# Attention by pairs of tiles, added matmuls in TensorE's waits, and other edits to the order of a gated cross-attention block

## The chip, the cores and the metric

One Trainium2 chip, one core of it. The metric is the device time of one execution in microseconds (us), the median over runs. The engines are TensorE (PE; PEld for its weight loads), VectorE (DVE), ScalarE (ACT), GpSimd (POOL) and SyncE (SP), which here issues most DMAs.

## The reference

The input x has 4 batches of 512 rows of 512 numbers (float32). Four residual steps follow each other, each on the layer-normalized x and each with a gate, tanh of a given number:

```python
x = x + tanh(g_xattn[0]) * quantized_expert(layernorm(x), fside, ctx)      # stage a
x = x + tanh(g_ffn[0])   * hadamard_ternary_ffn(layernorm(x), w_up, w_down) # stage b
x = x + tanh(g_xattn[1]) * attention_mix(layernorm(x), ctx, Wq, Wk)         # stage c
x = x + tanh(g_ffn[1])   * moe(layernorm(x), router, 32 experts, shared)    # stage r and after
```

- quantized_expert: for each batch, two int8 SmoothQuant products with silu(gate) * up between them. A product divides the activation columns by s and multiplies the weight columns by s (s from the column maxima of both), then scales every row of both by its maximum over 127, rounds, multiplies the integers and scales back.
- hadamard_ternary_ffn: a Walsh-Hadamard rotation, int8 rows, ternary weights, squared relu, then the same again.
- attention_mix: query and key from ctx, softmax of their product, and the mix of the rows of layernorm(x) transposed with that attention.
- moe: a router picks 4 of 32 experts for each row (256 rows at most for one expert), a shared expert, and a root-mean-square normalization ahead of both.

## The kernel before, in words

The kernel is written for each engine by hand, with semaphores. x lies in SBUF as 16 tiles of 128 rows (four for each batch, `TPB` = 4). Every stage is, for every engine, a Python generator that issues a few instructions and yields. The table `TURNS` gives for every engine the order in which the steps of the generators are issued: "a21 t1" is 21 steps of stage a, then one of t. So an engine works through one fixed list; what it waits for holds up all that stands behind it. The letters are a (first attention), b (feed-forward with ternary weights), c (second attention), r (rows of the last step), s (loading and splitting of the shared expert's weights into float16 high and low parts, 16 pieces of gate and up and 11 pieces of down), t (ternary weights), d (first chunks of the shared expert). While batch b is in stage b, batch b+1 is in stage a and batch b-1 in stage c. After the turns come the shared expert (L1334, L1359), the 32 routed experts (L1381, L1393), and the gathering of their rows.

Stage a, batch 0, has nothing beside it. ScalarE first waits for the gates and takes their tanh (L690 to L694), then normalizes four tiles (L734). TensorE transposes columns (L1038), VectorE takes column maxima (L1445), a root comes from POOL, s is spread over partitions (L1033), VectorE scales both operands (L1463, `scale_columns`) and takes row maxima (L1467, `row_scales`); ScalarE rounds rows by adding a large number (L713), TensorE transposes them (L1071; L1104 in the second product), ScalarE copies the integers (L717, L722), TensorE multiplies (L1085, L1119). Ternary pieces on ScalarE (L701: eight sums of absolute values; L709: four roundings of weights) stand between these.

Stage c, for each batch: projections, energies, softmax, transposed probabilities, then on VectorE statistics of all four tiles (L1431), moments (L1436, L1438), a root on POOL (L650), the shift (L1441); ScalarE normalizes (L899), TensorE transposes (L1293), ScalarE copies (L904, L908), TensorE mixes (L1302, after all four transposes), VectorE adds the mix to x (L1717). Banks 6 and 7 of PSUM serve all of these in turn.

## Time and profile before

| | us |
|---|---|
| median of 3 runs | 1247.81 |
| lowest and highest run | 1244.06, 1250.76 |
| the profiled execution | 1248.44 |
| its span, first to last instruction | 1246.6 |
| PE, DVE, ACT busy in the span | 1113.1, 801.9, 588.3 |
| POOL busy in the span | 165.1 |

The profile is one execution. Busy times are sums over an engine's instructions. The granted clock is that of TensorE, as a share of 2.4 GHz; its mean over the span is 0.948. "SPq" is the time in which SyncE issues a DMA. An idle time stands in brackets with what ended it.

### The profile page before, as it was taken

The numbers are of one execution on the slowest core, as the hardware profiler recorded it, in microseconds if no ns is written. First come the engines' busy times: TensorE is split into PE (matmuls) and PEld (weight loads), VectorE is DVE, ScalarE is ACT, GpSimd is POOL, SyncE is SP. The second block draws the span as 40 slices with busy tenths as digits, with TensorE's granted clock in tenths as the row PEclk, the third lists the DMA queues.
The fourth block names the chain that finished last, engine by engine and source line by source line (L and its number), as shares of the span: only waits on it lengthen the run. The fifth ranks groups of instructions, "written<-read, shape, count | busy, mean of one in ns | idle before, by whom it ended". The sixth has DMA issues, their size and how long they took to land.

```text
span 1246.6 us, 16334 instructions
## 1 busy us (share of the span) xinstructions
PE 1113.1 (89%) x6419; PEld 667.1 (54%) x6436; DVE 801.9 (64%) x1411; ACT 588.3 (47%) x887; POOL 165.1 (13%) x163
## 2 busy tenths in 40 slices
PE   3549889789899787999999999999999999999993
PEld 2325445445454343444444446777778778775441
DVE  4577887988988954532441234676676676773765
ACT  3745765884777753530220223555555555552210
POOL 0000010000000000000057600000000000001776
PEclk8669899899898988999999999999999999999997
DMA  8150140116004207470035572999999999984776
GB/s 327 54 185 18 35 152 18 34 67 254 18 1 139 81 34 193 157 324 1 1 144 207 194 216 72 295 290 309 310 302 302 302 273 283 279 209 163 224 225 206
DMA packets 181388, 215.03 MB, mean 172 GB/s; under 512 B 90816, under 2 KB 126272, under 8 KB 180800
## 3 DMA queue, kind: packets, MB, share of 16 engines
q1 hardware_dynamic: 171072, 180.43, 48.2%
q0 software_dynamic: 10240, 33.56, 8.2%
q8 instruction: 51, 0.84, 0.3%
q14 instruction: 25, 0.20, 0.0%
HBM read 125.62 MB, written 67.37 MB: 155 GB/s over the span
## 4 chain that ended last, share of the span: by engine, by line
PE 68%; DVE 13%; ACT 5%; DMA 5%; DVEq 3%; POOL 3%; issue 2%; SPq 1%; ACTq 0%; POOLq 0%
PE banks L1381 20%; PE banks L1334 13%; PE banks L1393 10%; PE banks L1359 7%; PE banks L1168 4%; PE banks L1302 3%; DMA rows_mem<-expert_rows,small_u 2%; POOL rows_mem L680 2%; PE banks L1143 2%; DVE small L1467 2%; PE banks L1190 2%; PE banks L1038 1%; ACT arena L713 1%; DVE small L1431 1%; DVEq L1466 1%
## 5 line engine op out<-in xcount | busy, mean ns | idle before, releaser
L1381 PE MATMUL banks<-rows_mem,arena 128*128 128x256 f16 (+1 forms) x2304 | 256.8, 273 | 1.0 <-issue 1.0
L1381 PEld LDWEIGHTS banks<-rows_mem,arena 128*128 128x128 f16 (+1 forms) x2304 | 234.4, 106 | 25.7 <-issue 1.2
L1334 PE MATMUL banks<-rowsT_mem,arena 128*128 128x512 f16 x924 | 203.6, 381 | 0.4 <-DVE arena L1771 0.4
L1334 PEld LDWEIGHTS banks<-rowsT_mem,arena 128*128 128x128 f16 x924 | 90.5, 98 | 110.9 <-issue 2.4
L680 POOL DMA_INDIRECT rows_mem<-expert_rows,small_u x64 | 71.8, 1122 | 454.6 <-DMA expert_rows<-arena 435.4
L1393 PE MATMUL banks<-arena 128*128 128x512 f16 (+1 forms) x576 | 129.7, 379 | 0.4 <-DVE arena L1938 0.4
L1359 PE MATMUL banks<-arena 128*128 128x512 f16 x528 | 114.8, 379 | 0.1
L949 ACT ACTIVATE arena<-banks 128x512 f32<-128x512 f32 x44 | 26.2, 595 | 173.8 <-PE banks L1334 173.8
L1006 ACT ACTIVATE arena<-banks 128x256 f32<-128x256 f32 (+1 forms) x96 | 36.7, 382 | 129.4 <-PE banks L1381 127.5
L1393 PEld LDWEIGHTS banks<-arena 128*128 128x128 f16 (+1 forms) x576 | 56.2, 98 | 61.9 <-issue 0.8
L1771 DVE SCALAR_TENSOR_TENSOR arena<-banks,arena 128x512 f32<-128x512 f32 x44 | 30.4, 690 | 90.5 <-ACT arena L949 89.4
L1359 PEld LDWEIGHTS banks<-arena 128*128 128x128 f16 x528 | 51.6, 98 | 62.7 <-DVE arena L1776 0.6
L670 POOL DMA_INDIRECT dispatched_rows<-rows_mem,small_u x64 | 62.5, 977 | 146.6 <-DVE small_u L1886 127.4
L1891 DVE SCALAR_TENSOR_TENSOR arena<-rows_mem,arena 128x1408 f16<-128x1408 f32 (+1 forms) x64 | 80.7, 1283 | 0.6 <-ACT arena L991 0.6
L1924 DVE SCALAR_TENSOR_TENSOR arena<-banks,arena 128x256 f32<-128x256 f32 (+1 forms) x96 | 40.2, 418 | 63.4 <-ACT arena L1006 63.4
L1891 DVE SCALAR_TENSOR_TENSOR arena<-arena 128x1408 f16<-128x1408 f32 (+1 forms) x64 | 80.8, 1283 | 0.0
L1168 PE MATMUL banks<-arena,rowsT_mem 128*128 128x512 f16 x256 | 66.2, 411 | 11.1 <-DVE rowsT_mem L1611 10.8
L1927 DVE TENSOR_TENSOR arena<-arena 128x256 f16<-128x256 f32 (+1 forms) x96 | 40.7, 424 | 46.3 <-ACT arena L1008 46.3
L991 ACT ACTIVATE arena<-arena 128x1408 f16<-128x1408 f32 (+1 forms) x64 | 68.6, 1094 | 1.9 <-DMA arena<-in_L_ffn_w_up_dram 1.9
L1008 ACT ACTIVATE arena<-arena 128x256 f16<-128x256 f32 (+1 forms) x96 | 40.0, 417 | 61.6 <-DVE arena L1924 61.6
L991 ACT ACTIVATE arena<-rows_mem 128x1408 f16<-128x1408 f32 (+1 forms) x64 | 68.5, 1094 | 0.0
L1953 DVE SCALAR_TENSOR_TENSOR X<-rows_mem,small,X 128x512 f32<-128x512 f32 x64 | 48.0, 750 | 20.3 <-DMA rows_mem<-expert_rows,small_u 17.3
(200 smaller groups left out, 1553.4 us busy)
## 6 DMA issues: line engine op xcount, KB each, us to landing
dispatched_rows<-arena SPq DMA_DIRECT2D x4, 4096.0 KB, 15.8
expert_rows<-arena SPq DMA_DIRECT2D x32, 512.0 KB, 5.6
rows_mem<-in_L_ffn_w_gate_dram SPq DMA_DIRECT2D x16, 704.0 KB, 6.5
rows_mem<-in_L_ffn_w_up_dram SPq DMA_DIRECT2D x16, 704.0 KB, 7.7
arena<-in_L_ffn_w_gate_dram SPq DMA_DIRECT2D x16, 704.0 KB, 5.8
...
```

Of the source, the lines that this page charges most:

```text
L670: pool.indirect_dma_start(out=dispatched, out_offset=bass.IndirectOffsetOnAxis(ap=scatter_at[:, c:c + 1], axis=0), in_=XR[:, T, :], in_off ...
L680: pool.indirect_dma_start(out=grow[c % NGR], out_offset=None, in_=expert_out, in_offset=bass.IndirectOffsetOnAxis(ap=gather_at[:, c:c + 1] ...
L991: act.activation(ew16[s][0:pn, 0, c0:c0 + cn], eraw[s][0:pn, c0:c0 + cn], ACT.Copy, scale=WS).then_inc(signal, 1)
L1168: last = pe.matmul(bank[2 + 2 * (t % 2) + h], sq16[:, a, h, k, t * P:(t + 1) * P], had[:, k * D:(k + 1) * D], start=(a == 0 and k == 0), s ...
L1334: last = pe.matmul(bank[gate_bank(b, c) + w], wt[:, wp, j, c * P:(c + 1) * P], XRT[:, b, xp, j, :], start=(n == 0 and j == 0), stop=(n == ...
L1359: last = pe.matmul(bank[t][:, :], hS[:, hp, c, t * P:(t + 1) * P], swd[:, wp, c, :], start=(n == 0 and c == 0), stop=(n == 2 and c == FSC ...
L1381: last = pe.matmul(bank[2 + c][0:fn, w * CAP:(w + 1) * CAP], wt[:, wp, j, f0:f0 + fn], erT[s][:, xp, j, :], start=(n == 0 and j == 0), sto ...
L1393: last = pe.matmul(bank[5 + t][:, :], eh[s][0:fn, hp, c, t * P:(t + 1) * P], ewd[s][0:fn, wp, c, :], start=(n == 0 and c == 0), stop=(n == ...
L1891: dve.scalar_tensor_tensor(ew16[s][0:pn, 1, c0:c0 + cn], eraw[s][0:pn, c0:c0 + cn], WS, ew16[s][0:pn, 0, c0:c0 + cn], ALU.mult, ALU.subtra ...
L1924: dve.scalar_tensor_tensor(esilu[0:fn, c, :], bank[2 + c][0:fn, CAP:2 * CAP], 1.0 / WS, esilu[0:fn, c, :], ALU.mult, ALU.mult).then_inc(e_ ...
L1927: dve.tensor_tensor(eh[s][0:fn, 1, c, :], esilu[0:fn, c, :], eh[s][0:fn, 0, c, :], ALU.subtract).then_inc(e_h, 1)
L1953: dve.scalar_tensor_tensor(xtile(T), grow[c % NGR], choice_w[:, c:c + 1], xtile(T), ALU.mult, ALU.add).then_inc(combined, 1)
```

## The change

- **Pairs of tiles in stage c.** Statistics, moments, root, shift, normalization, transposes and mix go by pairs: VectorE waits for two additions of stage b instead of four (`centre_pair`), TensorE transposes and mixes tiles 0 and 1 before it transposes tiles 2 and 3, which now wait for the mixing additions (`c_done`). In the last batch VectorE does the second pair's statistics ahead of all four mixing additions; in the others the first pair's additions come ahead of the second pair's statistics.
- **Added matmuls.** `keep_clock(n)` issues n matmuls of 128x128 by 128x512 of the constant table into bank 5, whose result nobody reads. They stand in batch 0 alone, ahead of eight waits of TensorE: 20, 5, 6, 20, 14, 10, 18 and 22.
- **Gates.** ScalarE begins with a tanh of a column of the constant table; the four tanh of the gates follow the normalization of batch 0.
- **Row scales.** VectorE takes the row maxima of the normalized rows before it scales the other operand; TensorE waits for that scaling (`q_scaled`) before it overwrites bank 1.
- **Turns.** The order of steps is new on every engine. In it, ScalarE does two of the eight sums of absolute values ahead of stage a's rounding, where there were six, and six ahead of the silu; all 11 down pieces come after stage c on VectorE, between the steps of r and d.

The diff, cut to its core (the strings of `TURNS` by their first and last lines):

```diff
 TURNS = {
     "PE": (
-        "a21 t1 a18 b2 a2 b4 a2 c1 b2 a2 b2 a2 c1 b2 c1 a2 b1 c1 b1 c1 b2 a4 b1 a2 b1 a2 b1 a2 b1 a1 b1 a1 b1 a1 c1 "
...
-        "b2 c1 b4 c2 b4 c2 b6 c2 b6 c1 b1 c1 b4 c1 b1 c1 b3 c8"
+        "a25 t1 a15 b1 a1 b3 a1 b2 a1 c1 a1 b1 a1 b1 a1 b1 a1 b1 a1 c1 a1 b1 c1 b1 c1 b3 a2 b1 a3 b1 a1 b1 a3 b1 a2 "
...
+        "b1 a2 b1 a3 b1 c2 b2 a2 b4 a2 b2 c1 b1 a1 c1 b3 a3 c1 a2 c1 a2 c2 a2 c4 b6 c2 b4 c2 b2 c1 b2 c1 b2 c2 b5 c1 "
+        "b3 c1 b3 c2 b1 c2 b3 c8"
     ),
     "ACT": (
-        "a4 t6 a1 t1 a13 s1 a1 t1 a2 t2 a2 t2 a9 b6 a4 b4 c1 b4 c1 b2 c1 b2 a4 b2 a2 b1 a2 b1 a4 b1 a2 b1 a2 c1 a1 "
...
-        "b1 c8 s11 r2 d1 r1 d1 r2 d1 r2 d1 r1 d2 r4"
+        "a4 t2 a15 s1 a2 t6 a2 t4 a9 b6 a4 b4 c1 b3 c1 b4 a2 b1 a6 b2 a1 b1 a1 b1 a2 b1 a3 b1 a2 c2 a1 b1 a1 b3 c2 "
...
+        "s1 d1 s1 r1 d1 s1 r2 s1 d1 s1 r2 d1 s1 r1 s1 d2 s3 r4"
     ),
     "DVE": (
-        "a20 s1 t1 a2 t1 a2 t1 a1 t1 a3 t1 a1 t1 a3 t3 a6 b3 a1 b1 a6 b6 a2 b1 a3 b3 a1 b1 a2 c1 a3 b4 a1 b7 c1 b1 "
...
-        "c1 s3 c1 s2 c1 s1 r3 s2 r1 r2 d1 r1 d1 r2 d1 r2 d1 r1 d2"
+        "a20 s1 a5 t1 a3 t1 a1 t1 a1 t1 a2 t4 a6 b3 a2 b1 a4 t1 a1 b5 a1 b1 a1 b1 a4 b1 a2 b3 a4 b11 c1 b1 c1 a2 b1 "
...
+        "b1 r1 b1 c4 b2 c7 r2 s1 r2 s1 r2 s1 d1 s1 r1 d1 s1 r2 s1 d1 s1 r2 d1 s1 r1 d2 s3"
     ),
...
-        "a2 c2 a2 c1 a1 r1 a1 c1 r1 s16 r1 s12 r2"
+        "a2 c2 a2 c1 a2 r1 c1 r1 s16 r1 s12 r2"
...
                 for b in range(BATCH):
-                    pool.wait_ge(c_var, b + 1)
-                    pool.tensor_tensor(rstd["c"], veps["c"], mhalf4, ALU.pow).then_inc(c_root, 1)
-                    yield
+                    for u in range(0, TPB, 2):
+                        pool.wait_ge(c_var, 2 * b + u // 2 + 1)
+                        pool.tensor_tensor(rstd["c"][:, u:u + 2], veps["c"][:, u:u + 2], mhalf4[:, u:u + 2],
+                                           ALU.pow).then_inc(c_root, 1)
...
             act.wait_ge(const_in, 16)
-            act.wait_ge(gates_in, 64)
-            act.activation(tg[:, 0:1], gates[:, 0:1], ACT.Tanh)
-            act.activation(tg[:, 2:3], gates[:, 1:2], ACT.Tanh)
-            act.activation(tg[:, 1:2], gates[:, 2:3], ACT.Tanh)
-            act.activation(tg[:, 3:4], gates[:, 3:4], ACT.Tanh).then_inc(tanh_ready, 1)
+            act.activation(tg[:, 0:1], tab[:, 0:1], ACT.Tanh)
+            act.drain()
+
+            def gates_tanh():
+                act.wait_ge(gates_in, 64)
+                act.activation(tg[:, 0:1], gates[:, 0:1], ACT.Tanh)
+                act.activation(tg[:, 2:3], gates[:, 1:2], ACT.Tanh)
+                act.activation(tg[:, 1:2], gates[:, 2:3], ACT.Tanh)
+                act.activation(tg[:, 3:4], gates[:, 3:4], ACT.Tanh).then_inc(tanh_ready, 1)
...
+                        if b == 0 and t == TPB - 1:
+                            gates_tanh()
                         yield
...
-                    act.wait_ge(c_nb, b + 1)
-                    for t in range(TPB):
-                        if t >= 2:
-                            act.wait_ge(c_xnT, TPB * b + t - 1)
-                        act.activation(xnC[:, t % 2, :], xtile(TPB * b + t), ACT.Identity, bias=nb["c"][:, t:t + 1],
-                                       scale=rstd["c"][:, t:t + 1]).then_inc(c_xn, 1)
-                        yield
-                        if t >= 1:
-                            act.wait_ge(c_xnT, TPB * b + t)
-                            act.activation(xnCT[:, :, (t - 1) * P:t * P], bank[6 + (t - 1) % 2].rearrange("p (j t) -> p j t", j=DC),
+                    for u in range(0, TPB, 2):
+                        act.wait_ge(c_nb, 2 * b + u // 2 + 1)
+                        for t in (u, u + 1):
+                            if t >= 2:
+                                act.wait_ge(c_xnT, TPB * b + t - 1)
+                            act.activation(xnC[:, t % 2, :], xtile(TPB * b + t), ACT.Identity, bias=nb["c"][:, t:t + 1],
+                                           scale=rstd["c"][:, t:t + 1]).then_inc(c_xn, 1)
+                            yield
+                        for t in (u, u + 1):
+                            act.wait_ge(c_xnT, TPB * b + t + 1)
+                            act.activation(xnCT[:, :, t * P:(t + 1) * P], bank[6 + t % 2].rearrange("p (j t) -> p j t", j=DC),
                                            ACT.Copy).then_inc(c_xT, 1)
                             yield
-                    act.wait_ge(c_xnT, TPB * (b + 1))
-                    act.activation(xnCT[:, :, (TPB - 1) * P:], bank[6 + (TPB - 1) % 2].rearrange("p (j t) -> p j t", j=DC),
-                                   ACT.Copy).then_inc(c_xT, 1)
...
+            def keep_clock(n):
+                for i in range(n):
+                    pe.matmul(bank[5], tab[:, 0:P // 2].bitcast(BF16), tab[:, 0:2 * P].bitcast(BF16),
+                              start=(i == 0), stop=(i == n - 1))
+
             def stage_a():
                 for b in range(BATCH):
+                    if b == 0:
+                        keep_clock(20)
...
+                    if b == 0:
+                        keep_clock(5)
                     pe.wait_ge(a_xn, TPB * (b + 1))
...
+                    if b == 0:
+                        keep_clock(6)
                     pe.wait_ge(q_s, 2 * b + 1)
                     spread(bank[0], rs_col, DC).then_inc(q_bc, 1)
                     yield
                     spread(bank[1], s_col, DC).then_inc(q_bc, 1)
                     yield
+                    if b == 0:
+                        keep_clock(20)
                     for t in range(2 * TPB):
                         pe.wait_ge(q_magic, 16 * b + t + 1)
+                        if t == 1:
+                            pe.wait_ge(q_scaled, b + 1)
...
+                    if b == 0:
+                        keep_clock(14)
                     pe.wait_ge(a_act, b + 1)
                     for j in range(CC):
                         column(b, j, actA, j)
                         yield
+                    if b == 0:
...
+                    if b == 0:
+                        keep_clock(18)
...
             def rows_in(b, t):
+                if b == 0 and t == 0:
+                    keep_clock(22)
                 pe.wait_ge(b_xn, TPB * b + t + 1)
...
-                    for t in range(TPB):
-                        pe.wait_ge(c_xn, TPB * b + t + 1)
-                        if t < 2:
-                            pe.wait_ge(c_pT, TPB * b + t + 3)
-                        else:
-                            pe.wait_ge(c_xT, TPB * b + t - 1)
-                        for j in range(DC):
-                            last = pe.transpose(bank[6 + t % 2][:, j * P:(j + 1) * P], xnC[:, t % 2, j * P:(j + 1) * P], ident)
-                        last.then_inc(c_xnT, 1)
-                        yield
-                    for t in range(TPB):
-                        if t < 2:
-                            pe.wait_ge(c_xT, TPB * b + t + 3)
-                        else:
-                            pe.wait_ge(c_done, TPB * b + t - 1)
-                        for j in range(DC):
-                            last = pe.matmul(bank[6 + t % 2], xnCT[:, j, t * P:(t + 1) * P], probT[:, j, :],
-                                             start=(j == 0), stop=(j == DC - 1))
-                        last.then_inc(c_mix, 1)
-                        yield
+                    for u in range(0, TPB, 2):
+                        for t in (u, u + 1):
+                            pe.wait_ge(c_xn, TPB * b + t + 1)
+                            if t < 2:
+                                pe.wait_ge(c_pT, TPB * b + t + 3)
+                            else:
+                                pe.wait_ge(c_done, TPB * b + t - 1)
+                            for j in range(DC):
+                                last = pe.transpose(bank[6 + t % 2][:, j * P:(j + 1) * P], xnC[:, t % 2, j * P:(j + 1) * P],
+                                                    ident)
+                            last.then_inc(c_xnT, 1)
+                            yield
+                        for t in (u, u + 1):
+                            pe.wait_ge(c_xT, TPB * b + t + 1)
+                            for j in range(DC):
+                                last = pe.matmul(bank[6 + t % 2], xnCT[:, j, t * P:(t + 1) * P], probT[:, j, :],
+                                                 start=(j == 0), stop=(j == DC - 1))
+                            last.then_inc(c_mix, 1)
+                            yield
...
-                dve.drain()
-                for t in range(TPB):
+            def moments(s, signal, t0=0, t1=TPB):
+                dve.drain()
+                for t in range(t0, t1):
                     dve.bn_aggr(mv[s][:, 2 * t:2 * t + 2], bn[s][:, 6 * t:6 * t + 6])
                 dve.drain()
-                dve.tensor_scalar(veps[s], var_of(s), 1e-5, None, ALU.add).then_inc(signal, 1)
-
-            def shift(s):
-                return dve.scalar_tensor_tensor(nb[s], mean_of(s), -1.0, rstd[s], ALU.mult, ALU.mult)
+                dve.tensor_scalar(veps[s][:, t0:t1], var_of(s)[:, t0:t1], 1e-5, None, ALU.add).then_inc(signal, 1)
+
+            def shift(s, t0=0, t1=TPB):
+                return dve.scalar_tensor_tensor(nb[s][:, t0:t1], mean_of(s)[:, t0:t1], -1.0, rstd[s][:, t0:t1],
+                                                ALU.mult, ALU.mult)
...
                     yield
+                    row_scales(xnA, 0)
+                    yield
                     dve.wait_ge(q_bc, 3 * b + 2)
-                    scale_columns(fs_buf, bank[1], D)
-                    yield
-                    row_scales(xnA, 0)
+                    scale_columns(fs_buf, bank[1], D).then_inc(q_scaled, 1)
                     yield
...
+            def centre_pair(b, u):
+                dve.wait_ge(b_done, TPB * b + u + 2)
+                stats("c", b, u)
+                stats("c", b, u + 1)
+                yield
+                moments("c", c_var, u, u + 2)
+                yield
+                dve.wait_ge(c_root, 2 * b + u // 2 + 1)
+                shift("c", u, u + 2).then_inc(c_nb, 1)
+                yield
+
+            def mixed(b, tiles):
+                for t in tiles:
+                    dve.wait_ge(c_mix, TPB * b + t + 1)
+                    dve.scalar_tensor_tensor(xtile(TPB * b + t), bank[6 + t % 2], tg[:, 2:3], xtile(TPB * b + t),
+                                             ALU.mult, ALU.add).then_inc(c_done, 1)
+                    yield
...
-                    dve.wait_ge(b_done, TPB * (b + 1))
-                    for t in range(0, TPB, 2):
-                        stats("c", b, t)
-                        stats("c", b, t + 1)
-                        yield
-                    moments("c", c_var)
-                    yield
-                    dve.wait_ge(c_root, b + 1)
-                    shift("c").then_inc(c_nb, 1)
-                    yield
-                    for t in range(TPB):
-                        dve.wait_ge(c_mix, TPB * b + t + 1)
-                        dve.scalar_tensor_tensor(xtile(TPB * b + t), bank[6 + t % 2], tg[:, 2:3], xtile(TPB * b + t),
-                                                 ALU.mult, ALU.add).then_inc(c_done, 1)
-                        yield
+                    for u in range(0, TPB, 2):
+                        yield from centre_pair(b, u)
+                        if b < BATCH - 1:
+                            yield from mixed(b, (u, u + 1))
+                    if b == BATCH - 1:
+                        yield from mixed(b, range(TPB))
```

## Rows read from the trace of the kernel before

**Rows 1.** Three stretches: length, busy us (instructions) by engine, PEclk, DMA share, GB/s.
```profile
0.00:93.00 93.00, 41.53 (x167) 28.01 (x170) 57.82 (x100) 49.27 (x73) 6.18 (x12) 0.69 0.55 190
93.00:469.00 376.00, 326.54 (x1548) 179.42 (x1560) 313.10 (x612) 253.41 (x367) 21.14 (x20) 0.95 0.21 71
469.00:500.00 31.00, 24.26 (x72) 11.85 (x73) 15.12 (x34) 12.07 (x19) 1.01 (x1) 0.83 0.75 195
```

**Rows 2.** Timeline, TensorE, 440 to 545 us: start, us, instruction [idle before, releaser].
```profile
474.76 1.97 PE L1293 MATMUL banks<-tab,rows_mem 128*128 128x128 f32 x8 [6.18 <-ACT rows_mem L899]
...
488.00 7.13 PE L1302 MATMUL banks<-rows_mem 128*128 128x512 f32 x16 [0.38 <-DVE X L1717]
494.97 10.52 PE L1334 MATMUL banks<-rowsT_mem,arena 128*128 128x512 f16 x48
```

**Rows 3.** Timeline, ScalarE, 0 to 100 us.
```profile
14.31 1.28 ACT L691 ACT_TABLE_LOAD   x1 [14.31 <-DMA small<-in_L_xattn_bk_dram]
...
15.99 2.91 ACT L734 ACTIVATE arena<-X,small 128x512 f32<-128x512 f32 x4
24.84 1.06 ACT L701 ACTIVATE rowsT_mem<-rows_mem 128x1024 f32<-128x1024 f32 x1 [5.94 <-DMA rows_mem<-in_w_down_T_dram]
...
30.99 1.06 ACT L701 ACTIVATE rowsT_mem<-rows_mem 128x1024 f32<-128x1024 f32 x1
```

**Rows 4.** Timeline, VectorE, 440 to 545 us.
```profile
468.62 0.75 DVE L1632 SCALAR_TENSOR_TENSOR X<-banks,small,X 128x512 f32<-128x512 f32 x1 [0.97 <-PE banks L1190]
...
473.69 0.16 DVE L1441 SCALAR_TENSOR_TENSOR small<-small 128x4 f32<-128x4 f32 x1 [1.12 <-POOL small L650]
```

**Rows 5.** The line that issues the transposing loads: duration in ns, then landing.
```profile
L513 SPq DMA_TRANSPOSE rowsT_mem<-normed_rows x4: 3908/4048/4096, 469.4 to 516.4; - x4
...
DMA to landing us min/median/max: 6.0/6.2/6.4
```

**Rows 6.** Timeline, VectorE, 0 to 100 us.
```profile
12.44 0.15 DVE L1441 SCALAR_TENSOR_TENSOR small<-small 128x4 f32<-128x4 f32 x1
...
78.15 2.29 DVE L1551 TENSOR_TENSOR X<-X,arena 128x2048 f32<-128x2048 f32 x1
...
85.83 0.16 DVE L1441 SCALAR_TENSOR_TENSOR small<-small 128x4 f32<-128x4 f32 x1
```

**Rows 7.** Timeline, TensorE, 92 to 300 us.
```profile
128.24 1.87 PE L1168 MATMUL banks<-arena,rowsT_mem 128*128 128x512 f16 x4 [1.90 <-DVE rowsT_mem L1611]
```

**Rows 8.** DMA issues, 0 to 130 us: size, us from issue to landing.
```profile
tab<-in_const_tab_dram SPq DMA_DIRECT2D x1, 241.0 KB, 2.7
```

**Rows 9.** Timeline, TensorE, 0 to 100 us.
```profile
9.85 3.84 PE L1038 MATMUL banks<-tab,arena 128*128 128x128 f32 x16 [9.85 <-DMA arena<-in_fside_BxS2xS_dram]
...
67.64 2.10 PE L1104 MATMUL banks<-tab,arena 128*128 128x128 f32 x8 [5.37 <-ACT arena L713]
...
86.98 1.94 PE L1134 MATMUL banks<-tab,rowsT_mem 128*128 128x128 f32 x8 [7.71 <-ACT rowsT_mem L837]
```

**Rows 10.** The chain of waits, 0 to 135 us: start, us, what.
```profile
28.96 2.20 DVEq L1466
...
47.84 4.09 ACT rows_mem L709 x2
...
55.77 1.98 PE banks L1038 x8
...
76.66 0.62 PE banks L1119 x2
...
92.01 5.65 PE banks L1143 x16
```

**Rows 11.** One stretch of batch 0, columns as in rows 1.
```profile
34.00:47.00 13.00, 10.17 (x38) 7.01 (x38) 2.95 (x5) 12.78 (x21) 0.00 (x0) 0.50 0.02 5
```

**Rows 12.** Who waited for whom, TensorE, 93 to 469 us.
```profile
PE banks L1071 <- ACT arena L713: 12.7, 9, 2.5
...
PE banks L1104 <- ACT arena L713: 8.2, 10, 1.6
```

9 lines of the change are left out of this document (5 added, 4 removed), and 24 rows, old and new, of the table TURNS.

## The prediction

> **What bounds the kernel now.** I read the page first, then its stretches by time, the chain of waits, and the timelines of TensorE, VectorE and ScalarE where the diff works. The profiled execution took 1248.44 us, of which 1.84 us lie around the span; the median of the three runs shown is 0.6 us lower.
>
> The span has two halves. From about 495 us on, the shared and the routed experts keep TensorE fed nearly without a gap; the diff moves nothing there, so whatever the first part gains or loses shifts the rest one for one. The first part has three stretches [rows 1]. In 0 to 93 us (batch 0 of the first attention, alone) TensorE works 41.5 of 93 us, at a granted clock of 0.69: a latency chain of small steps. In 93 to 469 us TensorE works 326.5 of 376 us, 49.5 us idle, and VectorE 313 us (0.83): several stages share both engines and neither has much to spare. In 469 to 500 us the last batch's second attention runs alone, at clock 0.83.
>
> **The end of the first part (the largest term).** The last product of stage b ends at 468.6 us. TensorE then stands idle 6.18 us, until statistics, root, shift and normalization of the first tile are done, and the first shared matmul starts at 494.97 us, 26.4 us after stage b [rows 2].
> After the change the first pair's statistics need only the additions of tiles 0 and 1, so its normalization is ready when stage b ends. By steps: the transposes of tile 0, 0.5 us (eight took 1.97 us at half clock [rows 2]; a quarter of that for four at full), a copy of 512 columns 0.7 us (four such passes of ScalarE took 2.91 us [rows 3]), two handoffs of 0.05 us: 1.3 us. Mix of two tiles: 7.0 us (16 in 7.13 us [rows 2]). Meanwhile the last pair's statistics, root and shift run: from the last addition's end, 469.4 us, to the shift took 4.5 us for four tiles [rows 4], so about 3.3 us for two; they end under the first mix, and only then do the mixing additions follow. Tile 2's transposes come at once after that mix, and tile 3's wait for the addition of tile 1 (0.75 us by the addition in [rows 4]): 1.45 us in all. Mix of the last two: 7.0 us. Sum 16.75 us, a gain of 9.6 us. The shared products then need the first gating product on VectorE for their third chunk; now two or three down pieces of about 0.7 us (512 columns, as that addition) stand ahead of it, part of them in the wait for the root: I take 0.6 us off. The transposing loads are issued behind the same last addition, 4.05 us each, and land 6.2 us after their issue [rows 5], the first at about 476 us, so they are in time. Down pieces moved behind the statistics cost nothing else: the matmuls that read them stand behind eleven chunks of the shared products. Term: **+9.0 us** (6 if the down pieces' loads, queued on SP behind those transposing loads, hold VectorE longer; at most 9.6).
>
> **The front: gates and row scales.** ScalarE's first instruction waits until 14.31 us for the four small gate loads, loads a table in 1.28 us, and normalizes from 16.0 us on [rows 3], while the shift it needs is done at 12.6 us [rows 6]. The early tanh on the constant table takes the table load into idle time, and the gates follow the four normalizations: 3.5 us. But 20 added matmuls of 512 columns now stand ahead of batch 0's first columns. Four took 1.87 us at half clock [rows 7], and 48 took 10.52 us at full [rows 2]: so I take 0.43 or 0.22 us for one. Begun when the constants land (the first load issued, 2.7 us to landing [rows 8]; about 3.4 us), they end between 7.7 and 12.0 us. The columns began at 9.85 us [rows 9], so they are 0 to 2.2 us late: 1.1 us taken, 2.4 us left. The row scales of the normalized rows no longer wait for the scaling of the other operand: 2.2 us [rows 10]. Two weight pieces of ScalarE, 1.23 us from one to the next in a run of six [rows 3], leave the chain there, some 2.2 us; but six now stand ahead of the silu, 7.4 us, where two weight roundings took 4.09 us from 47.84 us on [rows 10]: 47.8 − 2.4 − 2.2 − 2.2 + 7.4 = 48.4 us for a silu that began at 51.9 us. **+3.5 us** (2.4 to 4.6).
>
> **The front: added matmuls.** They total 115. Where TensorE waits they are hidden. For the 14 ahead of the gated rows' columns, the order puts the ternary total first, which needs all weight pieces, so they run from 49.0 us to 52.0 or 55.0 us, against rows ready at 52.3 us: 0 to 2.7 us late, 1.4 taken. The 18 ahead of the second quantized product's transposes fit at full clock, 3.9 us in a wait of 5.37 us [rows 9], and the other blocks alike. What they buy: eight TensorE pieces on the chain from 55.77 to 76.66 us sum to 8.4 us at half clock [rows 10]; at full, 4.2 us less. So stage a of batch 0 ends 3.5 − 1.4 + 4.2 = 6.3 us earlier (3.9 to 8.8).
> The 22 ahead of stage b's first transposes are another matter. TensorE's order puts a third column of batch 1 before them, and that column needs VectorE's first column maximum of batch 1, which VectorE does after stage b's shift (0.8 us later now, since the moments of batch 1 stand ahead of it). In before the shift ended 5.55 us after stage a's last addition, and the transposes began 6.5 us after it [rows 6, 9]. Now: 5.55 + 0.8 + 0.7 (maximum) + 0.1 + 0.6 (column) = 7.75 us, and then the 22, 4.75 us at full and 9.5 us at half clock: 12.5 to 17.2 us, 14.8 taken, that is **8.3 us late** (6.0 to 10.7). They give back the half clock that follows: 1.94 us of transposes, about as much of columns, and 5.65 us for 16 matmuls [rows 9, 10] that take 3.6 us at full: 0.9 + 0.9 + 2.0 = 3.8 us. Front in all: 6.3 − 8.3 + 3.8 = **+1.8 us** (−3.0 to +6.6).
>
> **A rule to weigh.** Between 34 and 47 us TensorE was busy 10.2 of 13 us, nearly all with transposes, and its granted clock stayed at 0.50, the 1.2 GHz level [rows 11]. The Trainium skill, "TensorE: Matmul & The Clock Gate", section "Part 4: PE-mode transpose", says that transposes do not count as activity for the clock as matmuls do; the trace agrees in that stretch. It speaks for real matmuls as filler and against counting on the full clock through the transposes behind them; by it the sum would be that of the second rival.
>
> **The middle.** Three batches run with stage c in pairs. The first pair's transposes and mix can go where TensorE waits for ScalarE in the second quantized product (L1104, 8.2 us in ten waits), and the earlier row scales relieve the first one (L1071, 12.7 us in nine waits), by at most 2.2 us in each of three batches: +14.8 us at best [rows 12]. Against it stands a second set of statistics per batch on a VectorE that is 0.83 busy: drain, veps, shift and a wait of 1.12 us for the root [rows 4], about 2.1 us, −6.4 us for three. The interleaving is new on every engine and no row shows it. I take the middle of the bounds, **+4.2 us**, since these waits are only partly the chain.
>
> Sum: 9.0 + 1.8 + 4.2 = 15.0 us; 1248.4 − 15.0 = **1233 us**.
>
> **The rivals.**
> *The fillers cost nothing and the waits fill.* For it: at full clock all blocks but one fit. Against: the clock is at half when most begin. Front 6.6, middle 8, end 9.6: 24 us, 1224 us.
> *The clock does not hold between the blocks.* For it: the stretch of transposes at 0.50. Against: from 93 us on, with transposes among matmuls, the clock is 0.95 [rows 1]. The 4.2 and 3.8 us are lost, and the blocks run at half: 1.1 + 1.4 + 2.4 us more. The front is −11, the sum 2 us: 1246 us.
> *The pairs only cost in the middle.* −6.4, front −3.0, end 9.0: 1249 us, no change.
> *Slower: VectorE stands at the mixing additions.* In batches 0 to 2 it has the first pair's additions ahead of the last pair's statistics, and waits there for a mix of 7.0 us; behind it stand stage a's and stage b's steps. For it: VectorE's 0.83 and its fixed order. Against: the turns put other work between them. A full mix waited for in each of three batches is 21 us: 9.0 + 1.8 − 21 = −10 us, 1258 us. It decides from 3.6 us a batch.
>
> **How the numbers follow.** Forecast (a gain of 6 to 22 us) 0.55, fillers free 0.13, clock not held 0.14, pairs only cost 0.08, VectorE stands 0.10. A measurement of this kernel can tell about 0.5%, 6.2 us, from no change: faster 0.72 (the first two and 0.04 of the third), same 0.18, slower 0.10. The bounds of the terms reach from 1217 to 1252 us; 1221 to 1248 us leaves out no more than 2 in 10.
>
> **What would show it.** Right: the time from stage b's end to the first shared matmul falls from 26.4 to about 17 us with no idle of 6 us; normalization starts near 12.6 us; the granted clock between 48 and 80 us is 1.00; stage b's first transposes wait behind the 22 matmuls by some 6 us. Wrong: clock 0.50 there still; VectorE idle on the mix in 180 to 400 us; the router or the first gating product waiting longer than a few us.

## The result, and the profile after

The changed kernel took 1242.23 us (median of 5 runs, 1240.34 to 1242.76) beside 1249.07 us for the kernel before; the ratio is 0.9944 (95% interval 0.9925 to 0.9964). Run again beside the experiments it took 1239.84 us, ratio 0.9934 (0.9910 to 0.9957). So it is faster by some 7 to 8 us (0.6%), about half of the 15 us forecast. Its profiled execution took 1240.34 us, span 1238.5 us.

Four places tell where the time came from and where it stayed. First the end of the first part, on TensorE (timeline: start, us, instruction, count [idle before, releaser]):

```profile
466.10 1.04 PE L1324 MATMUL banks<-tab,rows_mem 128*128 128x128 f32 x8
467.39 7.13 PE L1331 MATMUL banks<-rows_mem 128*128 128x512 f32 x16 [0.25 <-ACT rows_mem L915]
...
475.46 0.63 PE L1324 MATMUL banks<-tab,rows_mem 128*128 128x128 f32 x4 [0.50 <-DVE X L1737]
...
482.79 10.52 PE L1363 MATMUL banks<-rowsT_mem,arena 128*128 128x512 f16 x48
494.72 5.35 PE L1363 MATMUL banks<-rowsT_mem,arena 128*128 128x512 f16 x24 [1.41 <-DVE arena L1810]
502.31 17.41 PE L1363 MATMUL banks<-rowsT_mem,arena 128*128 128x512 f16 x72 [2.24 <-DVE arena L1810]
519.56 4.67 PE L1342 MATMUL banks<-arena,rowsT_mem 128*128 128x33 f16 x180
526.88 0.45 PE L1342 MATMUL banks<-arena,rowsT_mem 128*128 128x33 f16 x12 [2.65 <-issue]
527.18 3.36 PE L1363 MATMUL banks<-rowsT_mem,arena 128*128 128x512 f16 x8
```

The idle 6.18 us and 26.4 us of before [rows 2] have become no idle above 0.5 us and 16.7 us from stage b's end to the first shared matmul. (Stage b's end is taken, here and in the runs below, as the start of the transposes right behind it, 466.10; by the modelled end of its last product, 466.27, the gain is 9.9 us in place of 9.7.) But then TensorE waits twice for a gating product (L1810), 1.41 and 2.24 us, where before it waited 0.37 us once; the 72 matmuls after the second wait take 17.41 us instead of 15.7 (the pace of the 96 in 20.89 us before), at a granted clock of 0.81 at first (columns as in [rows 1]):

```profile
502.00:511.00 9.00, 8.69 (x33) 3.65 (x34) 7.06 (x12) 6.10 (x12) 0.00 (x0) 0.81 0.59 178
```

From the first shared matmul to the end of the router it is 44.4 us now and was 38.7 (494.97 to 533.70): 5.7 us of the gain are given back. Of these, 3.3 us are the waits for a gating product, 1.7 us the slower matmuls, and 0.6 us a longer "issue" time in the router (2.65 us, 2.06 before; see the last section). VectorE in that place (columns as in the timeline):

```profile
490.95 0.69 DVE L1803 SCALAR_TENSOR_TENSOR arena<-arena 128x512 f16<-128x512 f32 x1 [1.26 <-ACT arena L949]
491.56 1.41 DVE L1785 SCALAR_TENSOR_TENSOR arena<-arena,small,rows_mem 128x512 f32<-128x512 f32 x2
493.37 0.69 DVE L1803 SCALAR_TENSOR_TENSOR arena<-arena 128x512 f16<-128x512 f32 x1 [0.41 <-ACT arena L949]
493.98 0.68 DVE L1810 SCALAR_TENSOR_TENSOR arena<-banks,arena 128x512 f32<-128x512 f32 x1
495.88 0.69 DVE L1803 SCALAR_TENSOR_TENSOR arena<-arena 128x512 f16<-128x512 f32 x1 [1.22 <-ACT arena L949]
...
499.10 0.69 DVE L1803 SCALAR_TENSOR_TENSOR arena<-arena 128x512 f16<-128x512 f32 x1 [1.32 <-ACT arena L949]
...
500.97 0.69 DVE L1803 SCALAR_TENSOR_TENSOR arena<-arena 128x512 f16<-128x512 f32 x1
501.57 0.68 DVE L1810 SCALAR_TENSOR_TENSOR arena<-banks,arena 128x512 f32<-128x512 f32 x1
```

Each down split (L1803) is 0.7 us of VectorE, but it also waits 0.4 to 1.3 us for ScalarE's half of the same piece (L949), and everything behind it in VectorE's order waits too. ScalarE's eleven halves by themselves (duration, first and last start; what ended its idle time, us and times):

```profile
L949 ACT ACTIVATE arena<-arena x11: 612/613/630, 483.1 to 509.7; 128x512 f16<-128x512 f32 x11
  DMA arena<-in_L_ffn_sw_down_dram: 6.3, 1
```

So only the first half waited for its load, until 483.07 us, and VectorE took that piece up without a wait at 486.17. The other ten stand late in ScalarE's own order, among its normalizations, the table load of 1.28 us and the silu.

The front, on TensorE (batch 0's second quantized product, then stage b):

```profile
53.30 1.04 PE L1045 MATMUL banks<-tab,arena 128*128 128x128 f32 x8
...
58.71 4.05 PE L1050 MATMUL banks<-tab 128*128 128x512 bf16 x18
65.85 0.66 PE L1132 MATMUL banks<-tab,arena 128*128 128x128 f32 x4 [3.10 <-ACT arena L721]
66.84 1.11 PE L1132 MATMUL banks<-tab,arena 128*128 128x128 f32 x4 [0.33 <-ACT arena L721]
...
85.16 1.11 PE L1045 MATMUL banks<-tab,arena 128*128 128x128 f32 x4 [8.04 <-DVE small L1475]
86.07 7.12 PE L1050 MATMUL banks<-tab 128*128 128x512 bf16 x22
93.02 0.60 PE L1164 MATMUL banks<-tab,rowsT_mem 128*128 128x128 f32 x4
...
95.44 3.63 PE L1173 MATMUL banks<-arena 128*128 128x512 f16 x16 [0.95 <-DVE arena L1607]
```

ScalarE's early table load starts at 0.72 us and ends at 2.0 us instead of 14.31 to 15.6 [rows 3], and normalization begins at 12.41 us. But stage b's transposes, at 86.98 us before [rows 9], begin at 93.02, behind the 22 fillers (L1050). The third place is the clock (windows: length, busy us (instructions) by engine, granted clock, DMA share, GB/s):

```profile
57.00:63.00 6.00, 4.54 (x22) 2.14 (x22) 5.17 (x8) 3.12 (x2) 0.72 (x1) 1.00 0.00 0
63.00:69.00 6.00, 2.38 (x11) 1.74 (x12) 5.44 (x9) 4.29 (x9) 0.00 (x0) 0.80 0.00 0
69.00:76.00 7.00, 5.43 (x19) 2.26 (x17) 5.53 (x8) 2.75 (x5) 0.00 (x0) 0.68 0.46 137
93.00:99.00 6.00, 5.05 (x30) 2.95 (x29) 2.58 (x4) 4.01 (x6) 0.00 (x0) 1.00 0.11 43
```

Full during the fillers and falling behind them, where TensorE is idle for 3.1 us and then has transposes: all but the first of the second product's transposes take 1.11 us, as at half clock. The fourth place is the middle: from the end of the first rotation to stage b's end it is 367.0 us (99.07 to 466.10), 370.9 before (97.66 to 468.58), 3.9 us less (3.7 by the modelled end).

So by landmarks: front −1.4 us at the end of the first rotation, middle +3.9, end up to the first shared matmul +9.7, from there to the router's end −5.7: 6.5 us at that point. The span as a whole is 8.1 us shorter in these two executions. The other 1.6 us come later, above all at the end: from the start of the last 132 matmuls to the end of the span it is 47.6 us, 49.9 before, and the change moves nothing there.

### The profile page after: what moved, and what is told of

Read it like the earlier page. It is cut to its first block, busy times and chain, and to the rows that moved or that the text cites. A ratio compares the mean times of both kernels' runs of the same rounds, so it can differ in the third digit from the quotient of the medians.

```text
span 1238.5 us, 16606 instructions
## 1 busy us (share of the span) xinstructions
PE 1134.3 (92%) x6551; PEld 671.9 (54%) x6551; DVE 802.6 (65%) x1419; ACT 585.6 (47%) x886; POOL 166.0 (13%) x167
## 4 chain that ended last, share of the span: by engine, by line
PE 67%; DVE 16%; ACT 5%; DVEq 4%; DMA 4%; issue 2%; POOL 1%; SPq 0%; ACTq 0%
PE banks L1410 20%; PE banks L1363 13%; PE banks L1422 10%; PE banks L1388 7%; PE banks L1198 3%; DMA rows_mem<-expert_rows,small_u 3%; PE banks L1173 2%; PE banks L1331 2%; PE banks L1220 2%; DMA rows_mem<-in_w_down_T_dram 2%; DVE small L1460 2%; DVE X L1992 1%; DVE small L1497 1%; DVEq L1496 1%; DVE rowsT_mem L1631 1%
## 5 line engine op out<-in xcount | busy, mean ns | idle before, releaser
L684 POOL DMA_INDIRECT rows_mem<-expert_rows,small_u x64 | 69.1, 1080 | 455.0 <-DMA expert_rows<-arena 435.8
L1810 DVE SCALAR_TENSOR_TENSOR arena<-banks,arena 128x512 f32<-128x512 f32 x44 | 30.4, 691 | 86.5 <-ACT arena L956 85.4
L1198 PE MATMUL banks<-arena,rowsT_mem 128*128 128x512 f16 x256 | 62.0, 394 | 11.7 <-DVE rowsT_mem L1641 11.5
L1015 ACT ACTIVATE arena<-arena 128x256 f16<-128x256 f32 (+1 forms) x96 | 40.0, 417 | 61.8 <-DVE arena L1963 61.8
```

The costliest lines, as they stand in the source:

```text
L684: pool.indirect_dma_start(out=grow[c % NGR], out_offset=None, in_=expert_out, in_offset=bass.IndirectOffsetOnAxis(ap=gather_at[:, c:c + 1] ...
L1198: last = pe.matmul(bank[2 + 2 * (t % 2) + h], sq16[:, a, h, k, t * P:(t + 1) * P], had[:, k * D:(k + 1) * D], start=(a == 0 and k == 0), s ...
```

## The experiments

Theory A: two losses are separate and can be undone, the splits among the first gating products (5.0 us more than forecast) and the front (3.2 us less than forecast: the 22 fillers, and ternary steps of VectorE in batch 0's chain). Rivals: other work holds these places, or what is gained there is taken back later. The table gives landmarks of each profiled execution (us from the span's start: the addition to X of batch 0; stage b's first transposes; first shared matmul; first shared down product), then medians and ratios to the kernel before. The medians come from five sets of runs, each with the kernel before in it (1247.6 to 1249.8 us): across sets the ratios compare better.

```
run                         X add   stage b  shared   down     median   ratio [95%]
before                      78.15   86.98    494.97   560.94
changed kernel              76.00   93.02    482.79   554.76   1242.23  0.9944 [0.9925, 0.9964]
e0_changed_again            75.37   91.21    479.83   551.47   1239.84  0.9934 [0.9910, 0.9957]
e1_no22                     76.05   86.12    479.46   547.37   1230.90  0.9863 [0.9845, 0.9880]
e2_fillers_before_column    76.02   85.67    476.03   547.46   1234.35  0.9883 [0.9866, 0.9899]
e3_no_fillers               77.00   87.07    477.69   549.58   1235.98  0.9903 [0.9874, 0.9932]
e4_products_first           74.55   91.61    481.39   549.73   1237.93  0.9910 [0.9892, 0.9929]
e5_loads_first              75.61   92.52    482.17   553.50   1240.39  0.9947 [0.9930, 0.9965]
e6_ternary_out              72.12   89.27    479.14   550.72   1235.35  0.9895 [0.9879, 0.9912]
e8_last_pair_behind         76.92   93.35    488.38   558.18   1245.57  0.9974 [0.9956, 0.9992]
e9_loads_and_rows           75.43   91.88    481.05   551.02   1240.85  0.9924 [0.9908, 0.9940]
e10_fillers_and_end         75.82   85.90    473.76   535.56   1223.62  0.9809 [0.9782, 0.9836]
e11_and_ternary             73.00   83.03    477.92   539.92   1224.15  0.9808 [0.9784, 0.9832]
e12_pairs_ahead_everywhere  76.02   92.49    481.65   553.51   1241.50  0.9928 [0.9912, 0.9944]
```

Ten of these traces, of nine kernels, have the same code up to the addition to X, and it starts between 74.55 and 76.92 us (mean 75.8): that is how far a single landmark may be trusted. Distances between landmarks of one trace vary less.

**The changed kernel once more** (no edit).

> The changed kernel itself once more, beside the others of this set. Every theory: about 1242 (1240 to 1243), 0.5% below the kernel before.

As expected.

**The 22 fillers left out.**

```diff
-                if b == 0 and t == 0:
-                    keep_clock(22)
```

> The 22 filler matmuls ahead of stage b's first transposes are left out; nothing that is computed changes. Theory A (the fillers make stage b late): the first transposes L1164, which the changed kernel starts at 93.02, start when their rows and the third column are done, at about 86.3, 6.7 us earlier; the transposes and the first rotation (3.63 us at full clock) then run at half clock and take some 2 to 4 us more, so batch 0's rotation ends 3 to 5 us earlier and the whole is 2 to 5 us shorter than the changed kernel, about 1238. Rival B (the fillers pay for themselves): the granted clock of the next stretch stays at half for so long that the same 6 to 7 us are lost again, and the whole is within 1.5 us of the changed kernel's 1242. Rival C (the middle has slack for batch 0): the start moves by 6.7 us and stage b's last product still ends within 1 us of 466.1.

TensorE's timeline, at stage b's start and behind the router:

```profile
86.12 1.06 PE L1162 MATMUL banks<-tab,rowsT_mem 128*128 128x128 f32 x4
...
89.63 5.80 PE L1171 MATMUL banks<-arena 128*128 128x512 f16 x16 [0.74 <-DVE arena L1605]
...
516.21 4.97 PE L1340 MATMUL banks<-arena,rowsT_mem 128*128 128x33 f16 x192
521.03 2.32 PE L1361 MATMUL banks<-rowsT_mem,arena 128*128 128x512 f16 x10
523.61 6.65 PE L1361 MATMUL banks<-rowsT_mem,arena 128*128 128x512 f16 x30 [0.26 <-issue]
```

Stage b starts 6.9 us earlier and rotates at half clock; 3.6 us are left at the rotation's end (95.43 against 99.07), as theory A said. From the addition to X to the rotation's end it is 19.4 us, against 21.9 to 23.2 in the eight traces that have the 22 in this place. At the first shared matmul 3.3 us are left against the first trace of the changed kernel, 0.4 us against the second. The medians gain 9 to 11 us, more than that. Part of it is seen: the idle "issue" time ahead of the last router matmuls, 2.65 us in the changed kernel, is 0.26 us here, and the granted clock behind it is 1.00 (521 to 547 us; 0.94 in the changed kernel from the router's end to the first down product), which makes the first down product 4.1 to 7.4 us earlier. So the fillers cost some 3 us, and the "issue" time comes on top. The profiled executions differ by 4.5 and 6.7 us: some 4.5 us of the medians' difference no trace shows.

**The 22 fillers moved into the idle time ahead of the third column.**

```diff
+                        if b == 1 and n == 2:
+                            keep_clock(22)
                         if n >= 2:
                             pe.wait_ge(a_max, 12 * b + n - 1)
...
             def rows_in(b, t):
-                if b == 0 and t == 0:
-                    keep_clock(22)
                 pe.wait_ge(b_xn, TPB * b + t + 1)
```

> The same 22 fillers are issued before batch 1's third column instead of behind it, so in the 8.04 us in which TensorE stands idle anyway (77.1 to 85.2). Nothing that is computed changes. Theory A: the fillers take about 7 to 8 us of that idle time, the third column starts at 85.2 to 85.6 and runs at full clock (0.60 where it took 1.11), the first transposes start at about 85.8, 7 us earlier than 93.02, and the rotation keeps its 3.63 us; the whole is 4 to 7 us shorter than the changed kernel, about 1236. Rival B: there is nothing to gain over leaving the fillers out (the first experiment), because the clock is up there as well. Rival C: the 7 us are taken up by batch 0's slack before 466.1 and the whole stays at 1242.

```profile
77.20 4.70 PE L1050 MATMUL banks<-tab 128*128 128x512 bf16 x21
85.18 0.66 PE L1045 MATMUL banks<-tab,arena 128*128 128x128 f32 x4 [3.29 <-DVE small L1475]
85.67 0.60 PE L1164 MATMUL banks<-tab,rowsT_mem 128*128 128x128 f32 x4
...
89.14 3.63 PE L1173 MATMUL banks<-arena 128*128 128x512 f16 x16 [2.00 <-DVE arena L1607]
```

Theory A: the fillers fit into the wait and cost nothing, stage b starts 7.3 us earlier at full clock. The rotation ends 2.7 us ahead of the run without them, the first shared matmul comes 3.4 us ahead of it. The whole is not shorter than that run's: the first down product comes at the same time (547.46 and 547.37), since the issue time is back, 2.10 us here, and the median is 3.4 us higher, with intervals that overlap. So it is shown that the 22 cost nothing here, but not by the whole that they are worth more than none.

**No fillers at all** (all eight calls left out).

> All 115 filler matmuls are left out, nothing that is computed changes. Theory A (only the 22 are in the way, the other 93 stand in waits and each 0.5 us of a transposing step that they speed up is worth something): slower than the kernel without the 22 alone (1230.9) by 2 to 6 us, about 1235, since the column pieces of batch 0 (before: at half clock in the stretch from 34 to 47) fall back to half clock and the 14 fillers' 1.9 us come back. Rival B (the fillers buy nothing on this kernel): as without the 22, within 1.5 us of 1231, or faster.

The addition to X starts at 77.0 us, 1.2 us behind the mean of the ten but only 0.1 us behind the latest of them: the other 93 fillers buy about 1 us in stage a, if anything. By the medians the whole is 3.9 us faster than the changed kernel in the same set, with intervals that overlap: nothing shows a gain from the added matmuls as they stand. The expected price of 2 to 6 us against the run without the 22 alone is not to be read from the whole, since the issue time is back here (2.57 us); at the first shared matmul this kernel is 1.8 us ahead of that run.

**The products ahead of the splits.** Streams by letter: s splits, d gating products, r rows, c mixing. The constant AHEAD, the number of products in d, is 5 in place of 3, in this run and in those with loads moved below.

```diff
-ACT "c8 s1 r2 s1 d1 s1 r1 d1 s1 r2 s1 d1 s1 r2 d1 s1 r1 s1 d2 s3 r4"
+ACT "c8 s3 r2 d1 r1 d1 r2 d1 r2 d1 r1 d2 s4 d2 s4 d2 r4"
-DVE "c7 r2 s1 r2 s1 r2 s1 d1 s1 r1 d1 s1 r2 s1 d1 s1 r2 d1 s1 r1 d2 s3"
+DVE "c7 r2 s1 r1 s2 r1 r2 d1 r1 d1 r2 d1 r2 d1 r1 d2 s4 d2 s4 d2"
```

> The 11 down splits stand in another order among the turns of ScalarE and VectorE: three in the idle time before the last rows are normalized, none between there and the third gating product, the other eight behind the third and the fourth gating product. Nothing that is computed changes. Theory A (the splits in front of the gating products cost the 5.0 us by which the start of the shared products fell short of the forecast): the first and second product come by 493 and 498 instead of 493.98 and 501.57, TensorE's idle times of 1.41 and 2.24 us at 494.72 and 502.31 fall below 0.5 us each, and it reaches the router (519.56 in the changed kernel) some 4 us earlier; the whole is 3 to 5 us shorter, about 1238. Rival B (something else holds the start: the table load for the silu at 490.93, or the last rows' own work): the idle times stay above 1 us each and the whole stays within 1 us of 1242. Rival C (given back later): the idle times go and the same time is idle behind the third product, ahead of the router or ahead of the first down product, which must wait for all splits; the whole stays at 1241 to 1243.

```profile
481.39 31.56 PE L1363 MATMUL banks<-rowsT_mem,arena 128*128 128x512 f16 x144
512.79 3.77 PE L1342 MATMUL banks<-arena,rowsT_mem 128*128 128x33 f16 x144
520.31 1.55 PE L1342 MATMUL banks<-arena,rowsT_mem 128*128 128x33 f16 x48 [3.75 <-DMA rowsT_mem<-normed_rows]
```

Both waits are gone: 144 matmuls in one run, the router begins 31.4 us behind the first shared matmul where it was 36.8. Theory A on the place. But the router then waits 3.75 us for the last transposing load. Of the 5.4 us won at its start 4.1 are left at its end (40.3 us behind the first shared matmul), so rival C holds for the smaller part. By the medians the whole is 4.3 and 1.9 us below the two of the changed kernel. On SyncE's queue the rows' way out stands behind all eleven loads of down weights, which wait for the splits; it left at 508.0 us though the rows were ready at 498.3 (SyncE's timeline):

```profile
465.69 12.57 SPq L515 DMA_TRANSPOSE rowsT_mem<-normed_rows  x3
478.30 29.66 SPq L538 DMA_DIRECT2D arena<-in_L_ffn_sw_down_dram  x11
508.01 0.43 SPq L521 DMA_DIRECT2D normed_rows<-arena  x1
```

**Loads first.**

```diff
-SP "... s16 r1 s12 r2"
+SP "... s16 r1 s10 r2 s2"     # one transposing load, three loads of down weights, the other two transposing loads
-ACT "c8 s1 r2 s1 d1 s1 ..."   DVE "c7 r2 s1 r2 s1 r2 s1 d1 ..."
+ACT "c8 s6 r2 d1 r1 d1 ..."   DVE "c5 s3 c1 s1 c1 s1 r2 s1 r4 d1 r1 d1 ..."
```

> On SyncE's queue three loads of down weights stand behind the first of the three transposing loads (4.1 us each) in place of behind all three, and the last rows' way out stands ahead of the last two loads; six of the eleven splits stand in the idle time of ScalarE and VectorE between 475 and 488, three behind the third gating product, two behind the fifth. Nothing that is computed changes. Theory A (the late loads push the splits into the gating products' turns, and with the products first it is SyncE's order that holds the router: it waited 3.75 us for the last transposing load with the rows' way out issued at 508.0 though the rows were ready at 498.3): no idle of over 0.5 us between the first shared matmul and the router, the wait for the last transposing load falls below 1 us, and from the first shared matmul to the end of the router it takes 38 us or less, where the changed kernel takes 44.4 and the one with the products first 40.3; the whole is 5 to 7 us below the changed kernel run beside it. Rival B (splits among the last mixing additions hold these up): the first shared matmul comes over 1 us later after stage b's end than the 16.7 us of the changed kernel, and the gain is below 3 us.

A miss, by rival B's mechanism but not at its place, for the first shared matmul came 16.7 us behind stage b's end as in the changed kernel: the second three loads stood behind two transposing loads on SyncE (9.2 us), landed at 484.8 us, and the split waiting for them stood ahead of the last mixing addition, which came at 486.07 us; TensorE waited 3.94 us for the first gating product. The last rows' way out did leave earlier (502.9 us), and no wait for the last transposing load was left.

**Loads and rows.** Six loads behind the first transposing load, the rows' way out behind the sixth.

```diff
-SP "... s16 r1 s12 r2"
+SP "... s16 r1 s7 r2 s5"
-ACT "c8 s1 r2 s1 d1 s1 ..."   DVE "c7 r2 s1 r2 s1 r2 s1 d1 ..."
+ACT "c8 s5 r2 d1 r1 d1 r2 d1 r2 d1 r1 d2 s1 d4 r4 s5"
+DVE "c5 s3 c2 r3 s2 r3 d1 r1 d1 r2 d1 r2 d1 r1 d2 s1 d4 s5"
```

> The products' order of the run with the products first, with the splits spread again and SyncE's queue in another order: six loads of down weights stand behind the first transposing load, ahead of the other two; the last rows' way out stands behind the sixth load in place of behind the eleventh. Three splits fall between the second and the third mixing addition, two into VectorE's wait for GpSimd's root behind the last rows' statistics, one behind the third gating product, five behind the fifth. Nothing that is computed changes. Theory A (the loss of 5 us at the shared start is the splits' order on ScalarE and VectorE, and what the order with the products first gave back is SyncE's order): no idle above 0.5 us between the first shared matmul and the router, no wait of the router for the last transposing load, and from the first shared matmul to the end of the router 38 to 39.5 us (44.4 in the changed kernel, 40.3 with the products first); the whole is 5 to 6 us below the changed kernel (about 1235). Rival B (the transposing loads themselves hold something up wherever they stand): one of these waits is back with 2 us or more, and the whole is within 2 us of the run with the products first.

```profile
481.05 31.24 PE L1365 MATMUL banks<-rowsT_mem,arena 128*128 128x512 f16 x144
512.13 4.67 PE L1344 MATMUL banks<-arena,rowsT_mem 128*128 128x33 f16 x180
518.90 0.50 PE L1344 MATMUL banks<-arena,rowsT_mem 128*128 128x33 f16 x12 [2.10 <-issue]
...
528.60 22.58 PE L1365 MATMUL banks<-rowsT_mem,arena 128*128 128x512 f16 x96 [2.53 <-DVE arena L1812]
```

38.2 us from the first shared matmul to the router's end, as theory A said, and no wait for a product or a load inside. The whole did not follow (1240.85): the last five loads now stood behind the 4 MB load of all rows, the splits came at 521.6 us, and the sixth gating product was late by 2.53 us.

**Statistics of both pairs ahead of the mixing additions everywhere.**

```diff
-                        if b < BATCH - 1:
-                            yield from mixed(b, (u, u + 1))
-                    if b == BATCH - 1:
-                        yield from mixed(b, range(TPB))
+                    yield from mixed(b, range(TPB))
```

> In the first three batches, too, VectorE takes both pairs' statistics before the first mixing addition, as the changed kernel does for the last batch alone (and as the kernel before had it for all). Nothing that is computed changes. Theory A (in the middle TensorE has other batches' work to do while a pair waits, so the order of these steps is nearly free): stage b's last product ends within 2 us of the changed kernel's, measured from batch 0's first rotation (466.10 less 95.44, 370.7), and the whole is within 2 us of 1240 to 1242. Rival B (the interleaving gave the middle its 3.9 us): the stretch is 3 to 5 us longer, and so is the whole. Rival C (statistics early are better everywhere, as in the last batch): the stretch is 2 us or more shorter.

From the end of the first rotation to stage b's end 366.4 us, 365.9 in the control, 367.0 in the changed kernel's first trace; the whole is the same. Theory A: in the middle this order is free.

**The last pair's statistics behind the first pair's additions** (the other way round, for the last batch).

```diff
-                        if b < BATCH - 1:
-                            yield from mixed(b, (u, u + 1))
-                    if b == BATCH - 1:
-                        yield from mixed(b, range(TPB))
+                        yield from mixed(b, (u, u + 1))
```

> For the last batch, too, VectorE adds the first pair's mixing result before it takes the second pair's statistics; the rest stays. Nothing that is computed changes. Theory A (putting the last pair's statistics ahead of the mixing additions is what removes the 6 us wait ahead of the last mixing products): the statistics start behind the second mixing addition at 475.3 instead of 467.1, the second pair's normalization some 8 us later, and the first shared matmul comes 4 to 6 us later after stage b's end than the 16.7 us of the changed kernel; the whole is 4 to 6 us slower than the changed kernel. Rival B (pairs alone do it): the first shared matmul is under 1.5 us later and the whole within 2 us.

```profile
467.09 7.13 PE L1331 MATMUL banks<-rows_mem 128*128 128x512 f32 x16 [0.25 <-ACT rows_mem L915]
478.64 1.82 PE L1324 MATMUL banks<-tab,rows_mem 128*128 128x128 f32 x8 [4.42 <-ACT rows_mem L910]
```

22.6 us from stage b's end to the first shared matmul against 16.7, and 5.7 us slower than the changed kernel, as theory A said. Of the 9.7 us, pairs alone bring 3.8 and this order 5.9: an idle time of 4.42 us, and slower matmuls behind it (8.29 us for the second mix, 7.03 in the changed kernel).

**The ternary steps out of batch 0's chain.**

```diff
-DVE "a20 s1 a5 t1 a3 t1 a1 t1 a1 t1 a2 t4 a6 b3 a2 b1 a4 t1 a1 b5 ..."
+DVE "a20 s1 a5 t1 a7 t4 a6 b3 a2 b1 a4 t4 a1 b5 ..."
```

> The ternary weights' clips and casts on VectorE (1.22 us each) that the changed kernel has at 55.95, 58.26 and 61.66, between the column maxima, the scaling and the row maxima of batch 0, are moved behind its row maxima, and three of the four behind these to the idle time ahead of stage b. Nothing that is computed changes. Theory A (they stand in batch 0's chain): the row maxima come about 2.5 to 3.7 us earlier and the addition to X, at 76.00 in the changed kernel, starts at 72.5 to 73.5; stage b's first transposes, which wait for the normalization of these rows and the 22 fillers, start some 3 us earlier than 93.02, and the whole is 2 to 3.5 us shorter, about 1239. Rival B: the chain is held by ScalarE's ternary magic additions (52.07 to 60.1) or by GpSimd's root at 57.76, so the addition to X moves by less than 1 us. Rival C: the addition moves and the whole does not, because batch 0 has slack before 466.1.

The addition to X starts at 72.12 us, 3.7 us ahead of the mean of the ten, three times 1.22, and 2.4 us ahead of the earliest of them; the rotation ends at 95.32, where the traces with the same fillers have 97.3 to 99.4. Theory A on the front. The whole is 4.5 us below the control's median, more than forecast, though the two were not run in one set and their intervals overlap.

**Together.** The fillers moved, and the order of the loads-and-rows run with the 4 MB load behind the last load of down weights (SP "... s16 r1 s7 r2 s5 r1").

> Two edits together: the 22 fillers ahead of batch 1's third column, and the order of the run with six loads ahead and the rows' way out early, now with the last five loads of down weights ahead of the 4 MB load of all rows (behind which they landed at 521 and held the sixth gating product). Nothing that is computed changes. Theory A (the loss of the front and that of the shared start are two separate things): stage b's first transposes at 85.7, the first shared matmul at about 476, from it to the first shared down product 66 to 68 us (71.4 with the fillers moved alone, 70.0 with the loads and rows alone, 65.97 in the kernel before); the whole about 5 us below the run with the fillers moved alone, 1228 to 1231. Rival B (what is gained at the shared start is lost again behind it): the first down product comes earlier and the whole stays at 1233 to 1236.

```profile
473.76 31.24 PE L1366 MATMUL banks<-rowsT_mem,arena 128*128 128x512 f16 x144
504.84 4.97 PE L1345 MATMUL banks<-arena,rowsT_mem 128*128 128x33 f16 x192
509.67 26.06 PE L1366 MATMUL banks<-rowsT_mem,arena 128*128 128x512 f16 x120
535.56 24.77 PE L1391 MATMUL banks<-arena 128*128 128x512 f16 x114
```

1223.62 us, 1.9% below the kernel before and 16 us below the control, more than expected: from the first shared matmul to the first down product TensorE has no wait at all, 61.8 us, 4 us below the bound expected. It is the fastest version found, together with the next. How much of it is the new place of the 4 MB load alone, no run tells.

**And the ternary steps**, five behind the row maxima and three behind stage b's normalization ("a20 s1 a5 t1 a7 t5 a6 b3 a2 b1 a4 t3 a1 b5").

> The same with five of the ternary clips and casts behind the second product's row maxima and three behind stage b's normalization. Nothing that is computed changes. Theory A: the addition to X starts 3 us earlier than in the run without this edit, about 73; the three pieces delay stage b's low halves by some 2 us of it, so the first rotation comes 1 to 2 us earlier and the whole is 1 to 2 us shorter, 1226 to 1230. Rival B (the weights' later readiness holds the projections of the mixing stage: their loads wait for all four clips): the addition to X moves and the whole does not, or gets longer.

The addition to X moved by 2.8 us (73.00), and the whole did not: the three pieces held stage b's low halves, and the first rotation, behind an idle time of 3.19 us, ran 5.31 us as at half clock and ended at 94.3 us, 1.3 us later than without the edit. The place is rival B's, the mechanism another: the low halves, not the projections.

## Why the prediction was half right

The direction, the largest term and the place of the late fillers were right; the size was 15 us against 7. Step by step:

**The end up to the first shared matmul: right.** Forecast 16.75 us and a gain of 9.6, measured 16.7 and 9.7. The run with the last pair behind shows that the order ahead of the additions is worth 5.9 of it.

**The down pieces: the step that failed.** "I take 0.6 us off" was VectorE's own time for a piece that was not hidden. The measured loss to the router's end is 5.7 us, 5.1 of it ahead of the router. The step counted the two or three pieces ahead of the first gating product, by their duration. It left out the three more that stand ahead of the second (495.88, 499.10 and 500.97 us), and that each is a link of a chain between two engines: ScalarE's half, then VectorE's, in orders that on both alternate with normalization, silu and gating product, so that each engine waits for the other. It also put the slower matmuls behind such a wait at nothing, in a stretch of which the prediction said that "the diff moves nothing there". The bound of "6" for the whole term (3.6 us taken off the 9.6) was too small, as the term came out at 4.0 us, and its reason was another: the loads queued on SP held ScalarE once, and that once cost VectorE nothing. With the products first and SP's queue as it was, both of TensorE's waits (1.41 and 2.24 us) are gone and so is the slower stretch behind them, which shows that it was the order on the two engines.

**Stage a of batch 0: mis-sized.** Forecast 6.3 us earlier, measured 2.1 in the first trace (2.4 by the mean of the ten). Gates and row scales gave 4.3 us at the end of the gated rows' multiplication (55.7 to 51.4), better than the 3.5 forecast. The 14 fillers cost 1.9 (1.4 forecast). The full clock was to bring 4.2 us on eight pieces and brought some 0.8 up to the column maxima: columns 1.98 [rows 10] to 1.04 us and little else, for the clock fell again between the blocks. From 48 to 80 us it was 0.82, not the 1.00 that was to show the prediction right. That is the second rival's mechanism in this stage, though not in the next. The Trainium skill, "TensorE: Matmul & The Clock Gate", section "Part 4: PE-mode transpose", says that transposes do not count as activity for the clock as matmuls do. These rows agree with it but do not prove it: in the window from 63 to 69 us TensorE had nothing but transposes, and the grant fell to 0.80, then to 0.68, but TensorE was also idle for 3.6 of the 6 us. One ternary piece more than before stood between the scaling and the row maxima (61.66 us, 1.22 us), in an order that the diff shows and the sum did not go through; from the column maxima to the addition to X it is 20.8 us, 19.7 before. These make 4.3 − 1.9 + 0.8 − 1.1 = 2.1 us.

**The 22 fillers: right.** Forecast 8.3 us late and 3.8 given back. From the start of the addition to X to stage b's first transposes it was 8.8 us and is 17.0, 8.2 late; at the rotation's end 3.6 are left, so 4.6 came back. What the prediction did not ask is whether they had to stand there: one step earlier the same matmuls cost nothing.

**Front in all:** −1.4 us against +1.8, and −1.7 to +0.4 in the other traces with this front.

**The middle: right in size by luck.** 3.9 us against 4.2, which was the middle of two bounds 21 us apart. The waits that the term named did shrink (97 to 466 us: the first product's transposes waited 3.7 us in place of 12.7, the second's 3.8 in place of 8.2), but others grew by most of it (the rotations' wait from 0.4 to 6.6 us, stage c's transposes' wait for the normalization from 1.5 to 4.9, stage b's later transposes, L1214, from 3.3 to 6.3): TensorE's idle time in the middle fell by 3.1 us, from 49.0 to 45.9. Over the traces with this order it is 364.0 to 367.3 us, one trace of before 370.9. The order of statistics and additions is not what brought the 3.9 us (the run with both pairs ahead). Whether pairs, row scales or the rest of the order did stays open: no run separates them.

**The rivals.** "VectorE stands at the mixing additions" did not happen: between 180 and 400 us VectorE waited 4.1 us in all for the mix, 5.3 before. "Pairs only cost" did not happen either. "Fillers free" was reached by moving one block, and only together with the end's order: the combined kernel is at 1224 us, the figure of that rival by other means.
